# A graph and expert network on one core: shared weights prepared ahead of the second normalisation, shared tiles read on chip, own rows last in an expert's first graph tile

## The chip, the cores and the metric

The kernel runs on one core of a Trainium2 chip. The metric is the device time of one execution in microseconds. The engines run side by side, each through its own instruction queue in order, and wait for each other through semaphores: TensorE (PE: matmul; PEld: its weight loads), VectorE (DVE), ScalarE (ACT), GpSimd (POOL) and SyncE (SP, which here only issues DMAs). GpSimd issues the indirect DMAs, the gathers and scatters by index.

## The reference

All of it is float32 on 1250 rows of 512.

```
xn = layernorm(x)
# graph part: mean over neighbours, 4 experts of 2 layers, each row uses its best 2
gates  = softmax(xn @ gate_W + gate_b);  top_v, top_i = top_k(gates, 2)
layer(h, l) = relu(mean_in(h) @ Wl[e, l] + bl[e, l] + h @ Wr[e, l])
graph  = sum over the 2 chosen e of top_v * layer(layer(xn, 0), 1)
x = x + graph + linear_attention(xn)
# feed-forward: 1 shared and 16 routed experts, each row uses its best 3
xf = layernorm(x)
affinity = sigmoid(xf @ gate_w.T);  sel = top_k(affinity + bias, 3)
swiglu(g, u) = silu(g) * u
out = shared_expert(xf) + sum over sel of gating * routed_expert(xf)
return x + out
```

## The kernel before

**Tiles.** Rows stand in NT = 10 tiles of 128 (the last has 98). Products that need more than the fast matmul's precision are split: every operand has a high part (written by ScalarE) and a low part (the remainder, written by VectorE), and three matmuls replace one (high by high, high by low, low by high). So each operand costs a ScalarE and then a VectorE pass before TensorE may use it.

**Graph part.** For each of the four experts, layer one runs over all ten tiles (`first_layer`, line 1696). Its rows leave in two forms: GH and GL stay on chip for the sums over neighbours, and `tr` is stored to the DRAM tensor `hidden` by SP (line 438). Layer two runs only for the rows that chose this expert, in `chosen_tile`s of 128 such rows, some five or six in each expert, 21 in all. A chosen tile needs two gathers by row index, both issued by GpSimd:
- the rows of the count matrix, `arow <- counts` (`row_counts`, line 621). TensorE transposes them in ten pieces (`counts_back`, line 1723), ScalarE and VectorE copy them to `conv` (lines 828 and 1255), and they weigh GH and GL in the sum over neighbours (`summed`, line 1639). They are gathered and transposed one tile ahead: tile g prepares the counts of tile g + 1.
- the tile's own layer-one rows, `own <- hidden` (line 647), transposed (line 1757) and split into `owt` (lines 867 and 1300). These wait in an expert's first tile until the last layer-one rows are stored (`t_out`).

TensorE's order in a chosen tile is: `summed`; transposes of own rows; the previous tile's `summed_product` (not in the first tile); transposes of the sum (`agr`, line 1763); `counts_back` for the next tile; `own_product` (line 1703). GpSimd's order is: own gather, then the next tile's counts, then the output add of the previous tile. In the first tile of an expert GpSimd waits for the stores before it loads its registers, makes its index and gathers. After layer one SP loads the next expert's 2 MB of first weights, and after the last expert the 3 MB of the shared feed-forward weights into `raw`.

**Between the parts.** When the last graph rows are added to the output in DRAM, SP loads the rows back into X (line 463) and only then the gate weights and bias (lines 467 and 468). VectorE computes statistics (line 978) and writes normalised rows into XR (line 993). TensorE's queue: gate weight transposes (line 1775), three weight blocks of four transposes (line 1780), and then a loop over 12 steps with one more weight block, the four transposes of one row tile (line 1808) and the router's logits of the tile before (line 1488). ScalarE and VectorE split the weight blocks in the same loop (lines 909 and 1327). XR has 16 more columns for gates, slots and the row number; all of it is written to the DRAM tensor `slots` (line 472), from which tile after tile is read back into `xg`.

**Shared and routed tiles.** A feed-forward `tile` has 24 matmuls for gate and up, the transposes of the next tile's rows (line 1817), 12 matmuls for the down product of the previous tile (both at line 1834), and the transposes of `hid`. The first ten tiles belong to the shared expert: three are written out, since VectorE does the routing behind them, six run in a loop, and the last also splits the first routed expert's weights. VectorE's `gates` takes the gate and row number of a tile from `xg`. GpSimd adds each tile's y to the output by index (line 703) and, once the slots are known, scatters the rows to `slots` behind these adds (30 scatters at line 712). SP reads the next row tile (`next_rows`, line 492) and, between the fifth and the sixth, issues the first routed expert's weights (line 480).

The order of all this is written out by hand; nothing plans it.

Of the kernel before, what the change touches and what calls it, by code (L numbers as in the profile page):

```python
# [23 lines left out]
ACT = mybir.ActivationFunctionType  # L24
# [56 lines left out]
def program(nc, x, src, dst, gate_w, gate_b, wl, bl, wr, w_qkv, w_out, b_out, ffn_gate, ffn_bias,  # L81
# [193 lines left out]
    def sem(name):  # L275
# [16 lines left out]
        "fill_made", "f_consts", "f_filled", "f_small", "f_placed", "f_shared", "fgt_pe", "fgt_done",  # L292
# [53 lines left out]

    def bank4(b):
        return B[b][:, :].rearrange("p (k n) -> p k n", k=KD)
# [4 lines left out]
    def experts(eng, tile, between=lambda i: None):  # L353
# [23 lines left out]
    def _(sp):  # L377
# [89 lines left out]
        sp.dma_start(fg_raw[:, :], ffn_gate).then_inc(S["f_small"], 16)  # L467
        sp.dma_start(fb[:, :], ffn_bias.partition_broadcast(P)).then_inc(S["f_small"], 16)

        sp.wait_ge(S["xn_done"], 2 * NT)  # L470
        sp.wait_ge(S["f_consts"], 1)
        sp.dma_start(slots[0:NP, :].rearrange("(t p) c -> p t c", p=P), XR[:, :, :]).then_inc(S["f_shared"], 16)
# [9 lines left out]
        sp.wait_ge(S["f_shared"], 16)  # L482
        sp.dma_start(xg[:, :], slots[0:P, :]).then_inc(S["xg_in"], 16)
        tile_no = sp.alloc_register("sp_tile")
        sp.reg_mov(tile_no, 0)

        def next_rows():

            g = sp.snap(tile_no, min_val=0, max_val=TILES - 1)
# [38 lines left out]
    def _(pool):  # L528
# [128 lines left out]
        for e in range(GE):  # L657
            for t in t_out:
                pool.wait_ge(t, (e + 2) * 16 * NT // 2)
            _, n = tiles_of(pool, e)  # L660
            g = tiles_before(pool, count, e)
            chosen_tile(g, g * 3 + 2)
            pool.reg_add(count, count, 1)
            with pool.If(n > 1):
                with pool.Fori(1, n):
                    g = pool.snap(count, min_val=e + 1, max_val=GTILES - GE + e)
                    chosen_tile(g, g * 3 + 1)
# [28 lines left out]
        pool.wait_ge(S["f_shared"], 16)  # L696
# [47 lines left out]
    def _(act):  # L744
# [115 lines left out]

        def chosen_tile(g, first):
# [4 lines left out]
            act.wait_ge(S["owt_pe"], g + 2)  # L866
            act.activation(owt[0][:, :, :], bank4(4), ACT.Relu).then_inc(S["owt_h"], 1)  # L867
            act.wait_ge(S["agt_pe"], g + 1)
            act.activation(agt[0][:, :, :], bank4(3), ACT.Copy).then_inc(S["agt_h"], 1)
            counts_high(g + 1)  # L870

        count = tile_counter(act, "act_chosen")
        for e in range(GE):
# [8 lines left out]
            if e == 0:  # L882
                counts_high(0)
# [7 lines left out]

        act.wait_ge(S["var_done"], 2)
# [7 lines left out]
        for q in range(WB):  # L900
            if q >= 2:
                logits_out(q - 2)
            if 1 <= q <= NT:
                act.wait_ge(S["xt_pe"], NT + q)
                act.activation(xft[(q - 1) % 2][:, :, :], bank4((q - 1) % 2), ACT.Copy).then_inc(S["xt_done"], 1)

            act.wait_ge(S["prep_pe"], q + 1)
            dest = GUW[0][:, 0, :, cols(q)] if q < GU // P else DNW[0][:, 0, :, cols(q - GU // P)]
            act.activation(dest, bank4(PREP_BANKS[q % PRING]), ACT.Copy).then_inc(S["prep_h"], 1)
# [21 lines left out]
        def tile(e, first):  # L931
# [32 lines left out]
    def _(dve):  # L964
# [309 lines left out]
        for e in range(GE):  # L1274
# [19 lines left out]
            if e == 0:  # L1294
                counts_rest(0)

            def chosen_tile(g, first):
# [8 lines left out]
                counts_rest(g + 1)  # L1306
# [17 lines left out]
        normalise(XR, 1)  # L1324

# [3 lines left out]
        dve.wait_ge(S["fgt_pe"], 1)  # L1329
        dve.tensor_copy(fgT[:, :, :], B[2][:, 0:KD * NE].rearrange("p (k e) -> p k e", e=NE)).then_inc(S["fgt_done"], 1)  # L1330
        for q in range(WB):
            dve.wait_ge(S["prep_h"], q + 1)
            pair = [w[:, 0, :, cols(q)] for w in GUW] if q < GU // P else [w[:, 0, :, cols(q - GU // P)] for w in DNW]
            low_part(pair[1], pair[0], bank4(PREP_BANKS[q % PRING]), "prep_l")
        STEPS = 8

        def gates(n, c):
# [4 lines left out]
            dve.wait_ge(S["xg_in"], n * 16)  # L1342
# [3 lines left out]
            step(4, dve.tensor_copy(meta[:, 0, 1:2], xg[:, TCOL:TCOL + 1]))  # L1346
            step(5, dve.scalar_tensor_tensor(gprod[:, :], xg[:, SCOL:SCOL + 4], slot[:, 0:1], xg[:, GCOL:GCOL + 4],
# [10 lines left out]
        gates(1, 0)  # L1358
# [4 lines left out]
        def tile(e, first):  # L1363
# [25 lines left out]
            gates(g + 2, g * STEPS + STEPS)  # L1389
# [27 lines left out]
        def count_picks():  # L1417
# [5 lines left out]
            dve.wait_ge(S["f_shared"], 16)  # L1423
# [49 lines left out]
        gates(g + 1, g * STEPS + STEPS - 1)  # L1473
# [3 lines left out]
    def _(pe):  # L1477
# [240 lines left out]

        def counts_back(g):
# [7 lines left out]
        for e in range(GE):  # L1727
# [5 lines left out]
            if e == 0:  # L1733
                pe.wait_ge(S["ar_made"], NT)
                counts_back(0)

            def chosen_tile(g, first):
# [21 lines left out]
                if not first:  # L1759
                    summed_product(g - 1, e)  # L1760
# [4 lines left out]
                counts_back(g + 1)  # L1765
# [5 lines left out]
        wait_first(pe, "cv_h", last_tile + 2)  # L1771
        wait_first(pe, "cv_d", last_tile + 2)
        pe.wait_ge(S["f_small"], 32)
        for k in range(KD):
            last = pe.transpose(B[2][:, k * NE:(k + 1) * NE], fg_raw[:, cols(k)], ident[0:NE, 0:NE])
        last.then_inc(S["fgt_pe"], 1)
# [23 lines left out]
        for q in range(PRING - 1):  # L1800
            shared_block(q)
        for q in range(WB):
            if q + PRING - 1 < WB:
                shared_block(q + PRING - 1)
# [5 lines left out]
            if 1 <= q <= NT:  # L1810
# [9 lines left out]
        transpose_rows(1)  # L1820
# [5 lines left out]
        pe.reg_mov(tile_no, 0)  # L1826
        previous = pe.alloc_register("pe_previous")
# [91 lines left out]
```

## Time and profile before

| | |
|---|---|
| median of 3 runs | 1407.52 us (1406.91 to 1412.51) |
| the profiled execution | 1409.96 us, its span 1408.2 us |
| mean granted TensorE clock | 0.948 of full speed |
| busy: PE, PEld, DVE, ACT, POOL | 91%, 70%, 50%, 30%, 18% |
| chain of waits by engine | PE 73%, DMA 10%, DVE 7%, issue 5%, POOL 1%, ACT 1% |
| of it: own gathers, counts' gathers | 3%, 1% |
| of it: row tiles read from `slots` | 2% |
| of it: weight block transposes (line 1780), logits and other plain products (line 1488) | 3%, 14% |

The span runs from the first instruction to the last; a busy share is an average over stages with different limits. The chain of waits is followed back from the last instruction to what released each one, so its shares say what the end hung on. "issue" is time in which an engine waited for nothing that the profile shows. The granted clock is that of TensorE; 0.50 is 1.2 GHz and 1.00 is 2.4 GHz. In timelines a matmul's end is modelled, and x4 is four instructions shown as one line; what stands in square brackets is the engine's idle time before it and what ended it.

### The profile page before, as it was taken

What the parts mean: (1) busy time and instruction counts of PE and PEld (TensorE: products, weight loads), DVE (VectorE), ACT (ScalarE), POOL (GpSimd) and SP (SyncE); (2) the same over time, 40 slices, a digit from 0 to 9 for tenths busy, and PEclk for the clock granted to TensorE, in tenths of its full rate; (3) what the DMA queues carried; (4) which work ended last, traced back from release to release, by engine and by line L of the source; (5) the groups of instructions that cost most, each with busy time, mean ns of one, the idle gap of its engine ahead of it and who ended that gap; (6) DMA issues with size and microseconds to landing.
All of it is one profiled execution on the core that took longest, in us unless ns stands there. A gap on an engine that the chain in (4) does not pass through costs nothing.

```text
span 1408.2 us, 20357 instructions
## 1 busy us (share of the span) xinstructions
PE 1283.1 (91%) x6004; PEld 986.8 (70%) x6005; DVE 710.6 (50%) x1884; ACT 427.8 (30%) x760; POOL 249.7 (18%) x295
## 2 busy tenths in 40 slices
PE   5699999989999998999899977598999999999995
PEld 4354453778777886887778866476787887887783
DVE  5797765746453363245313522555464455436552
ACT  2022223235243243224322412231252244225431
POOL 2300000304102102310232012102721111111111
PEclk8699996999999998999999999799999999999998
DMA  9500000063423414342344143414873345336522
GB/s 353 204 1 1 1 31 0 1 211 118 142 93 108 136 53 150 87 131 75 125 101 131 53 150 83 159 35 133 247 235 68 59 135 136 60 61 186 166 48 35
DMA packets 74544, 151.31 MB, mean 107 GB/s; under 512 B 11730, under 2 KB 12464, under 8 KB 74484
## 3 DMA queue, kind: packets, MB, share of 16 engines
q1 hardware_dynamic: 56948, 104.80, 21.9%
q0 software_dynamic: 17536, 45.77, 14.9%
q8 instruction: 30, 0.49, 0.1%
q14 instruction: 30, 0.25, 0.1%
HBM read 89.18 MB, written 61.37 MB: 107 GB/s over the span
## 4 chain that ended last, share of the span: by engine, by line
PE 73%; DMA 10%; DVE 7%; issue 5%; POOL 1%; ACT 1%; POOLq 1%; DVEq 0%; SPq 0%; ACTq 0%
PE B L1834 21%; PE B L1696 16%; PE B L1488 14%; PE B L1703 6%; PE B L1639 5%; DMA own<-hidden,idxO 3%; PE B L1780 3%; PE B L1531 2%; DMA xg<-slots 2%; PE B L1817 1%; DMA arow<-counts,idxA 1%; DMA out_rows<-y,y_tok 1%; PE B L1876 1%; PE B L1723 1%; PE B L1621 1%
## 5 line engine op out<-in xcount | busy, mean ns | idle before, releaser
L1834 PE MATMUL B<-GUWH,xtH 128*128 (+1 forms) x344 | 145.0, 422 | 1.0 <-DVE xtL L1327 0.9
L703 POOL DMA_INDIRECT out_rows<-y,y_tok x44 | 68.6, 1558 | 390.7 <-ACT y L929 380.7
L1834 PE MATMUL B<-GUWL,xtH 128*128 (+1 forms) x344 | 136.4, 397 | 0.0
L1834 PE MATMUL B<-GUWH,xtL 128*128 (+1 forms) x344 | 136.2, 396 | 0.0
L1300 DVE SCALAR_TENSOR_TENSOR owtL<-B,owtH 128x512 fp32r<-128x512 f32 x21 | 14.5, 692 | 151.9 <-ACT owtH L867 151.9
L1075 DVE TENSOR_SCALAR key<-iota_key,keyT,neg_win 128x320 bf16<-128x320 int16 x240 | 87.1, 363 | 0.0
L1639 PE MATMUL B<-GH,conv 128*128 128x512 f32 x210 | 82.7, 394 | 2.5 <-ACT conv L828 2.5
L1639 PE MATMUL B<-GL,conv 128*128 128x512 f32 x210 | 82.7, 394 | 0.0
L1834 PE MATMUL B<-DNWH,htH 128*128 x176 | 76.0, 432 | 1.7 <-DVE htL L1327 1.7
L1834 PEld LDWEIGHTS B<-GUWH,xtL 128*128 128x128 f32 x344 | 65.0, 189 | 15.7
L1834 PEld LDWEIGHTS B<-GUWH,xtH 128*128 128x128 f32 x344 | 65.1, 189 | 13.4 <-issue 1.2
L1284 DVE TENSOR_TENSOR tr<-B,b 128x512 f32<-128x512 f32 x40 | 27.7, 691 | 91.6 <-PE B L1696 90.4
L1074 DVE TENSOR_SCALAR low<-iota_low,lowT 128x128 bf16<-128x128 int16 x240 | 61.6, 257 | 22.9 <-PE B L1531 21.7
L1834 PEld LDWEIGHTS B<-GUWL,xtH 128*128 128x128 f32 x344 | 65.3, 190 | 11.2
L1780 PE MATMUL B<-ident,raw 128*128 128x128 f32 x432 | 67.2, 281 | 5.9 <-DVE GUWL L1327 4.3
L822 ACT ACTIVATE hsXH<-XT 128x512 fp32r<-128x512 f32 x40 | 25.3, 632 | 151.0 <-PE B L1696 149.1
L1488 PE MATMUL B<-WQKV,XT 128*128 128x512 f32 x160 | 70.3, 592 | 0.0
L1834 PE MATMUL B<-DNWL,htH 128*128 x176 | 70.3, 399 | 0.0
L1780 PEld LDWEIGHTS B<-ident,raw 128*128 128x128 f32 x432 | 54.3, 145 | 22.5 <-issue 5.1
L1834 PE MATMUL B<-DNWH,htL 128*128 x176 | 70.0, 398 | 0.0
L929 ACT ACTIVATE y<-B,y_gate 128x512 f32<-128x512 f32 x44 | 30.3, 688 | 128.8 <-PE B L1834 91.0
L1696 PE MATMUL B<-W1H,hsXH 128*128 128x512 f32 x160 | 63.2, 395 | 1.2 <-DVE hsAL L1175 1.1
(357 smaller groups left out, 2898.4 us busy)
## 6 DMA issues: line engine op xcount, KB each, us to landing
raw<-in_L_ffn_expert_gate_up SPq DMA_DIRECT2D x16, 1024.0 KB, 5.3
xg<-slots SPq DMA_DIRECT2D x44, 264.0 KB, 2.7
slots<-fill SPq DMA_DIRECT2D x5, 2112.0 KB, 19.5
hidden<-tr SPq DMA_DIRECT2D x40, 256.0 KB, 2.0
raw<-in_L_ffn_expert_down SPq DMA_DIRECT2D x8, 1024.0 KB, 5.7
counts<-astage SPq DMA_DIRECT2D x10, 648.0 KB, 3.0
W1R<-in_L_gnn_Wr SPq DMA_DIRECT2D x4, 1024.0 KB, 5.6
W1R<-in_L_gnn_Wl SPq DMA_DIRECT2D x4, 1024.0 KB, 7.9
```

The lines of the kernel that those rows point to most:

```text
L703: pool.indirect_dma_start(out=out, out_offset=bass.IndirectOffsetOnAxis(ap=y_tok[:, 0:1], axis=0), in_=y[:, :], in_offset=None, compute_op ...
L929: act.activation(y[:, :], B[5][:, :], ACT.Copy, scale=y_gate[:, 0:1]).then_inc(S["y_done"], 1)
L1074: dve.tensor_scalar(low1[:, slot, v, :], iota_low[:, :], lowT[:, tile_col], None, ALU.is_equal)
L1075: return dve.tensor_scalar(key1[:, slot, v, :], iota_key[:, :], keyT[:, tile_col], neg_win[:, window], ALU.subtract, ALU.is_equal)
L1284: dve.tensor_tensor(tr[i % 2][:, :], B[2 - i % 2][:, :], b1[:, :], ALU.add).then_inc(S["t_done"], 1)
L1488: last = pe.matmul(bank, a, b, start=start and n == 0, stop=stop and n == len(todo) - 1)
L1531: last = pe.matmul(b, low1[:, lo_h, v, :], key1[:, lo_h, v, :], start=v == 0, stop=v == VISITS - 1)
L1639: last = pe.matmul(bank, counts[:, a, :], part[:, a, :], start=not begun and a == 0 and m == 0, stop=stop and a == NT - 1 and m == 1, skip ...
L1696: last = pe.matmul(B[2 - i % 2][:, :], rows[2 * (k // KD) + a][:, k % KD, :], W1[b][:, k, :], start=k == 0 and n == 0, stop=k == K2 - 1 an ...
L1703: last = pe.matmul(B[0][:, :], rows[a][:, k, :], W2[b][:, k0 + k, :], start=not begun and k == 0 and n == 0, stop=begun and k == KD - 1 an ...
L1780: last = pe.transpose(B[PREP_BANKS[q % PRING]][:, cols(k)], raw[:, q, cols(k)], ident[:, :])
L1834: last = pe.matmul(bank, rows[a][:, k, :], weights[b](k), start=k == 0 and n == 0, stop=k == KD - 1 and n == 2)
```

## The change

Three edits. In an expert's first graph tile (not in the others) own rows come last: GpSimd gathers the next counts first, and makes the own index before it waits for the stores; TensorE, ScalarE and VectorE handle the next counts before the sum's transposes, and own rows after them. The very first counts are transposed inside layer one, after its tile 7, instead of behind it. In the feed-forward, the gate weights are loaded before the rows, all 12 shared weight blocks are transposed and split before VectorE's statistics begin, and the row loop holds only row transposes and logits. The shared tiles take their rows from XR on chip: the write of XR to `slots`, ten reads of `xg` and the waits for them go; the nine shared tiles before the last are all written out, and routed tiles count their row reads in a register of their own. SP then issues the first routed expert's weights as soon as the slots are known.

```
 def experts(eng, tile, between=lambda i: None):
-        for i in range(SHARED_APART):
-            tile(0, False)
-            between(i)
-        with eng.Fori(SHARED_APART, NT - 1):
-            tile(0, False)
+        for i in range(NT - 1):
+            tile(0, False, i + 1)
+            if i < SHARED_APART:
+                between(i)
 ... SyncE
         made = tiles_made(sp)
+        wait_first(sp, "pr_pe", made)
+        sp.dma_start(fg_raw[:, :], ffn_gate).then_inc(S["f_small"], 16)
+        sp.dma_start(fb[:, :], ffn_bias.partition_broadcast(P)).then_inc(S["f_small"], 16)
...
-        sp.dma_start(slots[0:NP, :].rearrange("(t p) c -> p t c", p=P), XR[:, :, :]).then_inc(S["f_shared"], 16)
...
-        sp.dma_start(xg[:, :], slots[0:P, :]).then_inc(S["xg_in"], 16)
...
-        for i in range(NT):
-            if i == SHARED_APART + 2:
-                sp.wait_ge(S["f_slots"], 1)
-                chosen = expert_at(0)
-                for r in range(WB // RB):
-                    sp.wait_ge(S["prep_pe"], (r + 1) * RB)
-                    raw_blocks(chosen, r)
-            if i == NT - 1:
-                sp.wait_ge(S["f_placed"], 16 * NT * TOPK)
-            next_rows()
+        sp.wait_ge(S["f_slots"], 1)
+        chosen = expert_at(0)
+        for r in range(WB // RB):
+            sp.wait_ge(S["prep_pe"], (r + 1) * RB)
+            raw_blocks(chosen, r)
+        sp.wait_ge(S["f_placed"], 16 * NT * TOPK)
+        next_rows()
 ... GpSimd
-        def chosen_tile(g, taken):
+        def own_rows(g, taken, stored=None):
             wait_first(pool, "owt_pe", g + 1)
             take(1, g)
+            if stored is not None:
+                for t in t_out:
+                    pool.wait_ge(t, stored)
             wait_first(pool, "g_idx", taken)
             pool.indirect_dma_start(
                 out=own[:, :], out_offset=None, in_=hidden,
                 in_offset=bass.IndirectOffsetOnAxis(ap=idx[1][:, 0:1], axis=0)).then_inc(S["ow_in"], 16)
+        def next_counts(g, taken):
             pool.wait_ge(S["cv_pe"], g + 1)
             wait_first(pool, "meta_ok", g + 1)
             take(0, g + 1)
-            wait_first(pool, "g_idx", taken + 1)
+            wait_first(pool, "g_idx", taken)
             row_counts()
...
-            for t in t_out:
-                pool.wait_ge(t, (e + 2) * 16 * NT // 2)
...
-            chosen_tile(g, g * 3 + 2)
+            next_counts(g, g * 3 + 2)
+            own_rows(g, g * 3 + 3, (e + 2) * 16 * NT // 2)
 ... TensorE, and ScalarE and VectorE alike
-            if e == 0:
-                pe.wait_ge(S["ar_made"], NT)
-                counts_back(0)
+                if i == NT - 3 and e == 0:
+                    pe.wait_ge(S["ar_made"], NT)
+                    counts_back(0)
...
-                pe.wait_ge(S["ow_in"], g * 16 + 16)
-                for k in range(KD):
-                    last = pe.transpose(B[4][:, cols(k)], own[:, cols(k)], ident[:, :])
-                last.then_inc(S["owt_pe"], 1)
-                if not first:
+                if first:
+                    counts_back(g + 1)
+                else:
+                    own_transposed(g)
                     summed_product(g - 1, e)
                 pe.wait_ge(S["ag2_s"], g + 2)
                 for k in range(KD):
                     last = pe.transpose(B[3][:, cols(k)], agr[:, cols(k)], ident[:, :])
                 last.then_inc(S["agt_pe"], 1)
-                counts_back(g + 1)
+                if first:
+                    own_transposed(g)
+                else:
+                    counts_back(g + 1)
                 own_product(g, e, first)
 ... TensorE between the parts; ScalarE and VectorE do their part of all blocks ahead of the square root and normalise(XR, 1)
-        for q in range(PRING - 1):
+        for q in range(WB):
             shared_block(q)
-        for q in range(WB):
-            if q + PRING - 1 < WB:
-                shared_block(q + PRING - 1)
+        pe.wait_ge(S["f_small"], 32)
+        for k in range(KD):
+            last = pe.transpose(B[2][:, k * NE:(k + 1) * NE], fg_raw[:, cols(k)], ident[0:NE, 0:NE])
+        last.then_inc(S["fgt_pe"], 1)
+        for q in range(NT + 1):
             if q < NT:
                 pe.wait_ge(S["xn_done"], NT + q + 1)
                 for k in range(KD):
                     last = pe.transpose(B[q % 2][:, cols(k)], XR[:, q, cols(k)], ident[:, :])
                 last.then_inc(S["xt_pe"], 1)
-            if 1 <= q <= NT:
+            if q >= 1:
                 logits(q - 1)
 ... shared rows on TensorE; gates() on VectorE takes XR[:, shared] in place of xg in the same way
-        def transpose_rows(n):
-            pe.wait_ge(S["xg_in"], n * 16)
+        def transpose_rows(n, shared=None):
+            if shared is None:
+                pe.wait_ge(S["xg_in"], n * 16)
             for k in range(KD):
-                last = pe.transpose(B[2][:, cols(k)], xg[:, cols(k)], ident[:, :])
+                rows = xg[:, cols(k)] if shared is None else XR[:, shared, cols(k)]
+                last = pe.transpose(B[2][:, cols(k)], rows, ident[:, :])
             last.then_inc(S["xt_tpe"], 1)
```

## Rows read from the trace of the kernel before

**Rows 1.** Chain of waits, second expert's first tile: start us, us, what

```profile
528.54 0.02 POOLq L659
...
531.06 0.06 POOL own L647
...
533.13 5.59 DMA arow<-counts,idxA
```

**Rows 2.** Timeline of TensorE, first tiles of the first, second and fourth expert

```profile
414.87 1.25 PE L1723 MATMUL B<-ident,arow 128*128 128x128 f32 x10
...
425.93 0.66 PE L1757 MATMUL B<-ident,own 128*128 128x128 f32 x4 [0.95 <-DMA own<-hidden,idxO]
...
428.76 0.48 PE L1703 MATMUL B<-W2H,owtH 128*128 128x512 f32 x1
...
536.42 1.11 PE L1757 MATMUL B<-ident,own 128*128 128x128 f32 x4 [6.28 <-DMA own<-hidden,idxO]
...
540.82 0.78 PE L1703 MATMUL B<-W2H,owtH 128*128 128x512 f32 x1
...
825.00 1.11 PE L1757 MATMUL B<-ident,own 128*128 128x128 f32 x4 [7.71 <-DMA own<-hidden,idxO]
...
829.33 0.47 PE L1703 MATMUL B<-W2H,owtH 128*128 128x512 f32 x1
```

**Rows 3.** Timeline of TensorE between the parts

```profile
889.91 0.60 PE L1775 MATMUL B<-ident,fg_raw 16*128 16x16 f32 x4 [18.04 <-DMA fb<-in_L_ffn_expert_bias]
...
896.31 0.66 PE L1808 MATMUL B<-ident,XR 128*128 128x128 f32 x4 [2.18 <-DVE XR L993]
...
917.59 0.60 PE L1808 MATMUL B<-ident,XR 128*128 128x128 f32 x4
...
919.10 0.66 PE L1808 MATMUL B<-ident,XR 128*128 128x128 f32 x4
...
925.08 0.50 PE L1834 MATMUL B<-GUWH,xtH 128*128 128x512 f32 x1 [0.85 <-DVE xtL L1327]
```

**Rows 4.** Timeline of VectorE: first statistics, two low parts, last routing step

```profile
884.54 1.88 DVE L978 BATCH_NORM_STATS2 stats<-X 128x6 f32<-128x512 f32 x3 [11.06 <-DMA X<-out_rows]
...
900.41 1.27 DVE L1327 TENSOR_TENSOR GUWL<-B,GUWH 128x512 fp32r<-128x512 f32 x2
...
967.09 0.18 DVE L1465 CAST sl_u<-sl 128x30 uint32<-128x30 f32 x1
```

**Rows 5.** Timeline of TensorE, shared tile 5

```profile
989.24 0.66 PE L1817 MATMUL B<-ident,xg 128*128 128x128 f32 x4 [2.63 <-DMA xg<-slots]
```

**Rows 6.** The tile `own` alone: its 21 gathers

```profile
DMA to landing us min/median/max: 3.3/3.6/6.7
```

**Rows 7.** Timeline of ScalarE, second expert's first tile

```profile
537.57 0.60 ACT L867 ACTIVATE owtH<-B 128x512 fp32r<-128x512 f32 x1 [6.71 <-PE B L1757]
```

**Rows 8.** Groups of instructions on the page: busy us, mean ns, idle before

```profile
L1300 DVE SCALAR_TENSOR_TENSOR owtL<-B,owtH 128x512 fp32r<-128x512 f32 x21 | 14.5, 692 | 151.9 <-ACT owtH L867 151.9
```

**Rows 9.** Busy time by stretch: length, engines (instructions), granted clock, DMA share, GB/s

```profile
532.50:542.50 10.00, 5.70 (x22) 5.01 (x23) 2.06 (x5) 2.50 (x5) 2.34 (x4) 0.50 0.56 205
989.20:993.00 3.80, 3.76 (x12) 3.11 (x13) 1.35 (x6) 0.60 (x1) 2.90 (x3) 0.57 0.95 249
```

**Rows 10.** Timeline of SyncE: routed weights, first routed rows

```profile
972.79 0.95 SPq L480 DMA_DIRECT2D raw<-in_L_ffn_expert_gate_up  x2
...
1027.50 0.33 SPq L492 DMA_DIRECT2D xg<-slots  x1
```

**Rows 11.** Chain of waits, shared tiles: an output add, the first routed rows' transposes

```profile
972.86 9.85 DMA out_rows<-y,y_tok
...
1031.63 0.44 PE B L1817 x4
```

**Rows 12.** Waits: engine and line, released by: us in total, times, longest

```profile
PEld B L1780 <- issue: 5.1, 3, 4.5
...
PEld B L1696 <- issue: 1.8, 2, 1.3
```

More of the change, by code:

```diff
@@ L898, in logits_out @@
             act.activation(lgT[:, cols(i)], B[5][0:NE, 0:P], ACT.Copy).then_inc(S["f_lgdone"], 1)
[L900 to L909 removed]
+        for i in range(NT):
+            act.wait_ge(S["xt_pe"], NT + i + 1)
+            act.activation(xft[i % 2][:, :, :], bank4(i % 2), ACT.Copy).then_inc(S["xt_done"], 1)
+            if i >= 1:
+                logits_out(i - 1)
+        logits_out(NT - 1)
         act.wait_ge(S["xt_tpe"], 1)
@@ L929, in rows, with tile @@
             act.activation(y[:, :], B[5][:, :], ACT.Copy, scale=y_gate[:, 0:1]).then_inc(S["y_done"], 1)
-        def tile(e, first):
+        def tile(e, first, shared_next=None):
             g = act.snap(tile_no, min_val=0, max_val=TILES - 1)
@@ L1293, in _, with own_low @@
                     w2_low(e, k)
-            if e == 0:
-                counts_rest(0)
-            def chosen_tile(g, first):
+                if i == NT - 3 and e == 0:
+                    counts_rest(0)
+            def own_low(g):
                 dve.wait_ge(S["owt_h"], g + 1)
@@ L1301, in chosen_tile @@
                                          op0=ALU.max, op1=ALU.subtract).then_inc(S["owt_l"], 1)
-                if not first:
+            def chosen_tile(g, first):
+                if first:
+                    counts_rest(g + 1)
+                else:
+                    own_low(g)
                     epilogue(g - 1, e)
@@ L1305, in chosen_tile @@
                 rest(agt[1][:, :, :], bank4(3), agt[0][:, :, :]).then_inc(S["agt_l"], 1)
-                counts_rest(g + 1)
+                if first:
+                    own_low(g)
+                else:
+                    counts_rest(g + 1)
                 if first and e == 0:
@@ L1334, in _, with gates, row @@
             low_part(pair[1], pair[0], bank4(PREP_BANKS[q % PRING]), "prep_l")
+        dve.wait_ge(S["fgt_pe"], 1)
+        dve.tensor_copy(fgT[:, :, :], B[2][:, 0:KD * NE].rearrange("p (k e) -> p k e", e=NE)).then_inc(S["fgt_done"], 1)
+        normalise(XR, 1)
         STEPS = 8
-        def gates(n, c):
+        def gates(n, c, shared=None):
+            def row(c0, c1):
+                return xg[:, c0:c1] if shared is None else XR[:, shared, c0:c1]
             def step(k, ins):
@@ L1361, in _, with tile @@
         dve.reg_mov(tile_no, 0)
-        def tile(e, first):
+        routed = dve.alloc_register("dve_routed")
+        dve.reg_mov(routed, 0)
+        def tile(e, first, shared_next=None):
             g = dve.snap(tile_no, min_val=0, max_val=TILES - 1)
@@ L1388, in tile @@
             dve.wait_ge(S["y_done"], g + 1)
-            gates(g + 2, g * STEPS + STEPS)
+            gates(routed_tile(dve, routed) if shared_next is None else 0, g * STEPS + STEPS, shared_next)
             blocks(8)
@@ L1717, in summed_product, with own_transposed @@
             second_layer(agt, KD, True).then_inc(S["pr_pe"], 1)
+        def own_transposed(g):
+            pe.wait_ge(S["ow_in"], g * 16 + 16)
+            for k in range(KD):
+                last = pe.transpose(B[4][:, cols(k)], own[:, cols(k)], ident[:, :])
+            last.then_inc(S["owt_pe"], 1)
         def counts_back(g):
@@ L1764, in chosen_tile @@
                 last.then_inc(S["agt_pe"], 1)
-                counts_back(g + 1)
+                if first:
+                    own_transposed(g)
+                else:
+                    counts_back(g + 1)
                 own_product(g, e, first)
@@ L1798, in shared_block @@
             weight_block(q)
-        for q in range(PRING - 1):
-            shared_block(q)
-        for q in range(WB):
-            if q + PRING - 1 < WB:
-                shared_block(q + PRING - 1)
+        wait_first(pe, "cv_h", last_tile + 2)
+        wait_first(pe, "cv_d", last_tile + 2)
+        with pe.If(long > 0):
+            wait_first(pe, "cv_l", last_tile + 2)
+        for q in range(WB):
+            shared_block(q)
+        pe.wait_ge(S["f_small"], 32)
+        for k in range(KD):
+            last = pe.transpose(B[2][:, k * NE:(k + 1) * NE], fg_raw[:, cols(k)], ident[0:NE, 0:NE])
+        last.then_inc(S["fgt_pe"], 1)
+        for q in range(NT + 1):
             if q < NT:
@@ L1826, in _ @@
         pe.reg_mov(tile_no, 0)
+        routed = pe.alloc_register("pe_routed")
+        pe.reg_mov(routed, 0)
         previous = pe.alloc_register("pe_previous")
@@ L1847, in down, with tile @@
             after(KD - 1)
-        def tile(e, first):
+        def tile(e, first, shared_next=None):
             g = pe.snap(tile_no, min_val=0, max_val=TILES - 1)
@@ L1869, in tile @@
             pe.wait_ge(S["ht_l"], g + 1)
-            transpose_rows(g + 2)
+            transpose_rows(routed_tile(pe, routed) if shared_next is None else 0, shared_next)
             down(g, lambda k: block(2 * KD + k))
```

62 lines of the change are left out of this document (29 added, 33 removed).

## The prediction, made before the result was known

> **What bounds the kernel now.** I read the page's shares first, then the chain of waits, then timelines per engine where the chain leaves TensorE. TensorE is busy 91% of the span and carries 73% of the chain; the rest of the chain is mostly DMA (10%) and VectorE (7%). So only those places count where TensorE stands still or runs at half clock. The change touches three.
>
> First, each of the four graph experts has a first chosen tile, in which TensorE multiplies counts, then waits for the gather of the tile's own rows. In the second expert GpSimd wakes at 528.54, when the last layer-one rows are stored, but issues that gather only at 531.06 and the one of the counts at 533.13, which lands at 538.72 [rows 1]. TensorE stands 6.28 us before the own rows, and the own product starts at 540.82; in the fourth expert it stands 7.71 us and the product starts at 829.33 [rows 2]. The third repeats the second.
>
> Second, between graph and feed-forward TensorE stands 18.04 us until 889.91, prepares four weight blocks, and does the other eight among the row transposes; the first shared product starts at 925.08 [rows 3]. VectorE idles meanwhile: 11.06 us before the first statistics at 884.54 [rows 4].
>
> Third, in shared tile 5 TensorE stands 2.63 us for a row tile read back from DRAM [rows 5].
>
> **Part 1: own rows last.** POOL's register loads, the index copy and the wait on it are now done before the stored rows arrive, and the counts' gather goes out during layer one, behind nothing that TensorE needs. Of the 2.52 us from wake to issue [rows 1] some 0.4 stay (my choice: the register moves of one indirect DMA), so own rows are issued 2.1 us earlier. They now take 5.36 us from issue (531.06) to TensorE's start (536.42) [rows 1, 2], while 2 MB of next weights are on the way; the median of all own gathers is 3.6, the longest 6.7 [rows 6]. With the 660 KB counts gather no longer in flight I take 0.25 off; bounds are 3.6 and "lands at the same moment as now".
>
> After the landing only a short chain is left: transposes 1.11 at half clock or 0.66 at full, ScalarE's copy 0.60, VectorE's 0.69, hand-offs 0.1: 2.5 or 2.06 us [rows 2, 7, 8]. The counts' transposes and their copies, which lie there now, run in the time in which TensorE stands anyway. By expert:
> - second: 536.42 - 2.35 + 2.5 = 536.6 instead of 540.82 [rows 2]: 4.2 us. The third, with the same pattern, is priced alike.
> - fourth: 825.00 - 2.35 + 2.5 = 825.15 instead of 829.33 [rows 2]: 4.2.
> - first: ten transposes (1.25 us, of which 1.1 before the next matmul can start) move into layer one and push its end back [rows 2]; 425.93 - 2.35 + 1.1 + 2.06 = 426.7 instead of 428.76: 2.0.
>
> Against this stands the clock. From 532.5 to 542.5 it was granted 0.50, after the long stand [rows 9]. TensorE will still stand some 2 us, now directly ahead of the product. At half rate a matmul costs more (the first of the product 0.78 instead of 0.47 [rows 2]; I take 0.2 each for its 12); I assume seven of them, 1.4 us, against about 0.9, 0.9, 0 and 0 now: 3.1 us in all, taking half the case for the first expert. The part is 14.6 - 3.1 = 11.5 us; bounds 2 (own rows land no earlier; only the counts' tail goes) and 20 (3.6 us landings, full clock).
>
> The waits that it adds: POOL holds its next instruction, the own gather, behind the wait for the counts of the tile before, which were used long ago; nothing else is queued there. In the second tile of an expert, own rows are issued 1 us after the first tile's transposes and land (3.6 us [rows 6]) beside 32 matmuls, the first tile's own product and the second's count sums: nothing is late there.
>
> **Part 2: weights ahead of the normalisation.** All 12 blocks move to 872 to 881, where TensorE stands and VectorE idles. VectorE paces them: it is free at 884.54 - 11.06 = 873.5, and two low parts take 1.27 us together [rows 4], so 12 end at 873.5 + 7.6 = 881.1, 3.4 us before the first rows land. The gate weights' two small DMAs now go out before the row loads, which still wait for the last output add, so SP delays nothing. Price nothing; were the cover gone (preparation past 884.5), the statistics would be late by what is over, 0 to 5 us. The chain rows loaded, statistics, square root, first normalised tile is unchanged: the first row transposes start at 896.31 as now [rows 3].
>
> From there one round of a tile without a weight block takes 919.10 - 917.59 = 1.51 us (transposes and logits, TensorE's own time) [rows 3]. Ten rounds 15.1; the first evacuation 0.65, of which 0.5 is covered by the second tile's transposes; half clock at the start, since TensorE has stood from 881 to 896, taken as 2.0 us (four us of work at half rate; now the same slow stretch hits other work); then the transposes of shared tile 0 from on-chip rows 0.66, copies 0.60 and 0.69 and hand-offs 0.2. Sum 17.25 + 2.15 = 19.4: first shared product at 915.7 instead of 925.08. Gain 9.4; bounds 6.5 (longer slow stretch, statistics 1.2 late) and 11.4 (no slow stretch). The write of the normalised rows and their read-back lay beside the weight blocks and cost nothing before; their removal gives nothing here.
>
> **Part 3: shared tiles read on chip.** The stand of 2.63 us ahead of 989.24 goes [rows 5], and the half clock after it: 0.57 granted over 989.2 to 993.0 loses 0.43 x 3.8 = 1.6 us [rows 9]. Together 4.2. SP, no longer held by row reads, issues the first routed expert's 3 MB once slots are known (967.3) instead of at 972.79 [rows 4, 10]. There it left together with an output add that took 9.85 us [rows 11]; it now precedes it by 5 us. GpSimd's scatter behind this add resumes earlier, by about 4 us, and so does TensorE's work. The scatter has to keep up: the first routed rows are read at 1027.50 after the last scatter and used at 1031.63 [rows 10, 11]. I take 0.6 off for a mismatch: 3.6, bounds 0 and 5. Unrolling the shared tiles is priced at nothing (rival C).
>
> **Sum.** 11.5 + 9.4 + 3.6 = 24.5. The profiled execution took 1409.96 (span 1408.2 and 1.8 around it): 1385.5. The median is 2.4 below the profiled execution, so 1383.
>
> **Rivals.**
> A. The own gather stays behind the weight loads. If what lands it is the end of the queued weights, issuing it earlier gives nothing: part 1 is 2 to 4 us, the sum 16, the median 1391.5. For it: 5.36 us with 2 MB of weights and 6.7 with 3 MB [rows 1, 2, 6]. Against it: the counts' gather, issued 2 us behind the own one, is larger and yet lands only 2.3 us after it [rows 1, 2]. The Trainium skill, "DMA: Bandwidth & Descriptors", section "Queues, rings and completion order", says that each DMA engine goes round the queues it has work for, packet by packet. 
> B. GpSimd paces the shared tiles. If the output add stays near 9.85 us, the scatters end as now, TensorE arrives 4 us earlier and waits there with a fresh slow stretch; part 3 gives 0 and the median is 1387. For it: GpSimd's issues follow one another up to 1027. Against: the 3 MB that shared the engines with the add have a 5 us start.
> C. Slower: straight code starves. Six more shared tiles are written out for TensorE, VectorE and ScalarE, and code is fetched while scatters and weights fill the DMA engines. The longest such wait of TensorE in the feed-forward is 4.5 us [rows 12]; with 1.6 for the clock, six tiles give 36 us, 11.5 more than the gains: 1419. It decides from 4.1 us per tile. Against it: the forty layer-one tiles, written out, show two such waits, 1.8 us in all [rows 12]. The Trainium skill, "Runtime: NRT & Kernel Launch", section "Instruction fetch mechanics", has it the other way: fetch runs ahead in straight code and a taken branch breaks it. By that rule unrolling would gain; no stall at the loop's end is visible here, so I give it no gain.
> D. Graph gains are given back: later tiles of an expert wait for gathers of their own, so an earlier first tile would only wait longer in the second. Part 1 gives 2, the sum 15, the median 1392.5. Against: the second tile's gather moves with the first tile's transposes.
>
> **Numbers.** Forecast 0.62, A 0.17, B 0.09, C 0.04, D 0.04, the rest 0.04 for parts that interact unseen. The bounds give gains of 8.5 to 36.4, so 1371 to 1399 holds forecast, A, B and D. A measurement of this kernel can tell 0.5%, 7 us, from no change: faster 0.92, same 0.04, slower 0.04.
>
> **What would show it.** Right: in first tiles the own gather issued within 0.5 us of GpSimd's wake, TensorE's transposes of counts ahead of those of own rows, product starts 4 us earlier behind the last layer-one matmul; no weight transposes after the first statistics, logits rounds near 1.5 us, first shared product near 19.4 us behind the first row transposes; no wait on a row read before the first routed tile. Wrong: own rows landing as late as now behind layer one's end, statistics waiting on low parts, rounds of 2 us, TensorE waiting for the first routed rows, or waits of TensorE for nothing shown in the written-out tiles.

## The result, and the profile after

The changed kernel takes 1397.32 us (median of 4 runs, 1394.48 to 1401.73) against 1408.54 for the kernel before beside it: ratio 0.9905, 95% interval 0.9882 to 0.9928. It is 11.2 us faster, where 24.5 were forecast and 1383 predicted; the time lies near the upper end of the range of 1371 to 1399. The execution whose profile was taken is the slowest of the four, 1401.73 us with a span of 1400.0, so the traces differ by 8.2 us and not by 11.2.

**Part 1, the graph's first tiles.** The last matmul of layer one in the second expert, before and then after, and the rest of TensorE's timeline in its first tile, after:

```profile
525.22 0.39 PE L1696 MATMUL B<-W1H,hsAL 128*128 128x512 f32 x1
```

```profile
529.52 0.39 PE L1717 MATMUL B<-W1H,hsAL 128*128 128x512 f32 x1
...
534.29 1.26 PE L1750 MATMUL B<-ident,arow 128*128 128x128 f32 x10
535.38 0.60 PE L1789 MATMUL B<-ident,agr 128*128 128x128 f32 x4
540.71 1.11 PE L1743 MATMUL B<-ident,own 128*128 128x128 f32 x4 [4.72 <-DMA own<-hidden,idxO]
543.32 0.77 PE L1724 MATMUL B<-W2H,owtH 128*128 128x512 f32 x1 [1.51 <-DVE owtL L1308]
...
548.16 0.59 PE L1724 MATMUL B<-W2H,owtL 128*128 128x512 f32 x1
548.58 0.39 PE L1660 MATMUL B<-GH,conv 128*128 128x512 f32 x1
```

The order is the intended one: counts, sum, own rows, product. But the own rows come 10.8 us behind layer one's end (540.71 against 529.91), as before (536.42 [rows 2] against 525.61). They still end a stand, and the twelve matmuls of the product last from 543.32 to 548.6, 0.43 us each. The chain of waits there, and SyncE's timeline, after (start us, us, what):

```profile
532.85 0.02 POOLq L643
...
533.80 6.86 DMA own<-hidden,idxO
```

```profile
531.03 0.43 SPq L413 DMA_DIRECT2D W1R<-in_L_gnn_Wr  x1
531.51 0.57 SPq L413 DMA_DIRECT2D W1R<-in_L_gnn_Wl  x1
```

GpSimd wakes at 532.85 and issues 0.95 us later, where it took 2.52 [rows 1]. The gather now takes 6.86 us from issue. The page's list of DMA issues (count, KB each, median us to landing) has for the second half of the next weights

```profile
W1R<-in_L_gnn_Wl SPq DMA_DIRECT2D x4, 1024.0 KB, 8.8
```

and of the two loads of this expert alone the trace has

```profile
DMA to landing us min/median/max: 5.7/7.1/8.6
```

531.51 + 8.6 is 540.1, and the own rows land at 533.80 + 6.86 = 540.66. Busy time by stretch (length; engines; granted clock; DMA share; GB/s), after:

```profile
532.00:537.00 5.00, 3.98 (x25) 3.28 (x23) 1.46 (x3) 2.10 (x4) 1.01 (x1) 1.00 0.98 321
537.00:542.00 5.00, 1.11 (x4) 0.71 (x4) 0.69 (x1) 0.30 (x2) 0.00 (x0) 0.63 0.58 222
542.00:549.00 7.00, 5.68 (x14) 4.52 (x15) 5.79 (x11) 4.60 (x9) 2.58 (x4) 0.53 0.43 127
```

The DMA engines are all but full (0.98) in the first stretch and still busy in the second, in which the rows land. The clock falls during the stand and is at its lower level (0.50) for nearly all of the product. Before, the counts' transposes and their copies lay in a part of the slow stretch [rows 2, 9].

**Part 2, between the parts.** TensorE, and below it VectorE, after:

```profile
875.62 1.91 PE L1803 MATMUL B<-ident,raw 128*128 128x128 f32 x16
878.37 4.75 PE L1803 MATMUL B<-ident,raw 128*128 128x128 f32 x32 [0.84 <-DVE GUWL L1342]
...
899.97 1.97 PE L1837 MATMUL B<-ident,XR 128*128 128x128 f32 x8 [16.50 <-DVE XR L1002]
...
906.78 0.66 PE L1837 MATMUL B<-ident,XR 128*128 128x128 f32 x4
...
908.35 0.66 PE L1837 MATMUL B<-ident,XR 128*128 128x128 f32 x4
...
919.79 0.50 PE L1867 MATMUL B<-GUWH,xtH 128*128 128x512 f32 x1 [0.76 <-DVE xtL L1342]
```

```profile
877.54 4.87 DVE L1342 TENSOR_TENSOR GUWL<-B,GUWH 128x512 fp32r<-128x512 f32 x8
882.33 2.47 DVE L1342 TENSOR_TENSOR DNWL<-B,DNWH 128x512 fp32r<-128x512 f32 x4
...
888.40 1.88 DVE L987 BATCH_NORM_STATS2 stats<-X 128x6 f32<-128x512 f32 x3 [3.47 <-DMA X<-out_rows]
```

All 12 blocks stand where TensorE stood, and VectorE is done with them at 884.80 and still idles 3.47 us before the first rows. A round of row transposes and logits is 908.35 - 906.78 = 1.57 us. From the first statistics to the first shared product it is 919.79 - 888.40 = 31.39 us, before 925.08 - 884.54 = 40.54 [rows 3, 4]: 9.15 gained. The statistics themselves start 3.86 us later than before: that is what the graph lost in this execution.

**Part 3, shared tiles.** The chain of waits, GpSimd's and TensorE's timeline, after:

```profile
967.34 8.35 DMA out_rows<-y,y_tok
...
1017.19 3.06 DMA slots<-XR,sl_u
1020.58 3.67 DMA xg<-slots
```

```profile
976.50 0.96 POOL L712 DMA_INDIRECT slots<-XR,sl_u  x1 [3.75 <-DMA out_rows<-y,y_tok]
```

```profile
1024.30 0.66 PE L1848 MATMUL B<-ident,xg 128*128 128x128 f32 x4 [1.86 <-DMA xg<-slots]
```

The stand inside the shared tiles [rows 5] is gone. GpSimd stands 3.75 us for an output add and then issues without a gap; its last scatter, and the read of the first routed rows behind it, end a wait of 1.86 us on TensorE. The first down product behind the read of the second routed row tile, in the chain of waits before and then after:

```profile
1059.24 2.81 PE B L1834 x12
```

```profile
1052.16 2.80 PE B L1867 x12
```

From the first shared product to there it is 132.4 us (919.79 to 1052.16) instead of 134.2 (925.08 [rows 3] to 1059.24): 1.8 gained. The last 1.1 us of the 8.2 between the two traces lie behind it.

### The profile page after: what moved, and what is told of

Read it like the earlier page. It is cut to its first block, busy times and chain, and to the rows that moved or that the text cites. A ratio compares the mean times of both kernels' runs of the same rounds, so it can differ in the third digit from the quotient of the medians.

```text
span 1400.0 us, 20256 instructions
## 1 busy us (share of the span) xinstructions
PE 1285.5 (92%) x6004; PEld 984.1 (70%) x6005; DVE 709.7 (51%) x1884; ACT 428.9 (31%) x760; POOL 251.5 (18%) x295
## 4 chain that ended last, share of the span: by engine, by line
PE 67%; DMA 12%; DVE 7%; issue 7%; POOL 4%; ACT 1%; POOLq 1%; DVEq 1%; SPq 0%; ACTq 0%
PE B L1867 19%; PE B L1717 15%; PE B L1509 15%; PE B L1724 6%; DMA own<-hidden,idxO 5%; PE B L1660 3%; PE B L1803 3%; PE B L1552 2%; DMA xg<-slots 2%; POOL slots L712 1%; POOL chosen_ids L602 1%; PE B L1848 1%; PE B L1743 1%; DMA out_rows<-y,y_tok 1%; PE B L1909 1%
## 5 line engine op out<-in xcount | busy, mean ns | idle before, releaser
L1867 PE MATMUL B<-GUWL,xtH 128*128 (+1 forms) x344 | 136.7, 397 | 0.0
L1308 DVE SCALAR_TENSOR_TENSOR owtL<-B,owtH 128x512 fp32r<-128x512 f32 x21 | 14.5, 692 | 145.3 <-ACT owtH L863 145.3
L1867 PEld LDWEIGHTS B<-GUWH,xtH 128*128 128x128 f32 x344 | 65.2, 190 | 12.6 <-DVE xtL L1342 0.9
L1867 PEld LDWEIGHTS B<-GUWL,xtH 128*128 128x128 f32 x344 | 65.3, 190 | 11.2
```

The source lines that it names most:

```text
L1867: last = pe.matmul(bank, rows[a][:, k, :], weights[b](k), start=k == 0 and n == 0, stop=k == KD - 1 and n == 2)
```

## The experiments

Times are medians; the ratio to the kernel before, run on the same chip, stands with its 95% interval. The table is read from TensorE's timelines of one execution each, in us behind the end of layer one (the modelled end of its last matmul), experts 1 to 4; the last column adds up how far behind it the four products end:

| kernel | own rows at TensorE | own product starts | its twelve matmuls take | product's end, sum of four |
|---|---|---|---|---|
| before | 10.9, 10.8, 10.8, 12.2 | 13.7, 15.2, 14.5, 16.6 | 3.0, 3.9, 3.7, 3.0 | 73.7 |
| changed | 10.7, 10.8, 10.5, 10.6 | 13.3, 13.4, 13.0, 13.2 | 5.5, 5.4, 5.1, 4.9 | 73.9 |
| e1_own_only | 10.6, 10.5, 10.8, 10.6 | 13.2, 13.1, 13.4, 13.3 | 4.5, 4.8, 4.5, 4.7 | 71.6 |
| e2_no_own | 11.6, 10.9, 11.6, 12.4 | 14.6, 15.3, 15.4, 16.7 | 3.0, 3.0, 3.0, 3.8 | 74.8 |
| e3_hold_weights | 7.1, 7.2, 7.1, 7.1 | 9.3, 9.4, 9.2, 9.4 | 4.6, 3.0, 3.0, 4.2 | 52.1 |
| e4_keep_warm | 10.3, 10.8, 10.7, 10.5 | 12.5, 12.9, 12.8, 12.6 | 3.0, 3.0, 3.0, 3.0 | 62.8 |
| e6_hold_half | 8.8, 8.7, 8.5, 7.1 | 10.9, 10.9, 10.7, 9.4 | 4.4, 5.5, 4.6, 4.5 | 60.7 |
| e8_hold_later | 7.1, 7.1, 7.1, 7.1 | 9.3, 9.2, 9.3, 9.3 | 3.0, 4.6, 4.6, 3.0 | 52.2 |
| e10_hold_no_own | 9.8, 8.6, 8.7, 8.7 | 13.6, 14.2, 14.1, 14.1 | 3.0, 4.2, 4.0, 4.3 | 71.5 |

**The edit alone, and the change without it.** e1_own_only is the kernel before with the first-tile hunks of the diff, e2_no_own the changed kernel with these hunks reversed.

> The kernel before with the first-tile edit alone (part 1). Theory 1, drawn from the two traces: issuing the own gather 2 us earlier lands it no earlier, because the next weights' 2 MB are ahead of it, and the own product, now directly behind TensorE's stand, runs at half clock. The trace of the changed kernel has the end of the graph 4.2 us later, so this kernel is slower than before by 2 to 5 us: 1410.5 to 1413.5. Rival, the forecast: the edit gains 11.5 us, 1397, and what is missing was lost elsewhere.

> The changed kernel with the first-tile edit undone (parts 2 and 3 alone). Theory 1: the other two parts carry the whole gain (9.5 + 1.8 and some 1 us at the routed tiles' start) and this is faster than the changed kernel by 2 to 5 us: 1392 to 1395. Rival, the forecast of part 1: it is 11.5 us slower than the changed kernel, 1409. If part 1 is worth nothing either way, 1397.

e1: 1410.68, ratio 0.9994 (0.9976 to 1.0012). e2: 1398.53, ratio 0.991 (0.9876 to 0.9944), against 0.9905 with the edit. e1 is not the 2 to 5 us slower that were expected, nor e2 faster than the changed kernel. So part 1 is worth nothing that can be measured, neither the forecast's 11.5 us nor the loss that I had read from the slowest execution's trace; parts 2 and 3 carry the gain. In both pairs the own rows come 0 to 1.8 us earlier, the product starts 0.5 to 3.5 us earlier and takes up to 2.5 us longer.

**What sets the landing.** e3_hold_weights:

```
             sp.wait_ge(S["l1_pe"], (e + 1) * NT)
+            s, _ = tiles_of(sp, e)
+            sp.wait_ge(S["ow_in"], s * 16 + 16)
             if e + 1 < GE:
                 first_weights(e + 1)
```

> The changed kernel, but SyncE issues the next expert's first weights (behind the last expert the shared weights) only when the own rows of the first tile have landed. Rival A as the cause: the own gather lands 3.5 to 4.2 us after its issue instead of 6.5 to 6.9, the own product starts about 3 us earlier in each of four experts: 12 us, 1385 to 1388. If the gather's own time or GpSimd's issue sets the landing: 6 us or more from issue still, 1397; late weights would then show as waits of ScalarE on them and cost at most a few us.

1385.41, ratio 0.9824 (0.9784 to 0.9864). TensorE's timeline, second expert:

```profile
530.07 0.66 PE L1745 MATMUL B<-ident,own 128*128 128x128 f32 x4 [1.14 <-DMA own<-hidden,idxO]
```

That is 7.2 us behind layer one's end, and own rows come 3.5 us earlier in every expert. So the loads ahead of the gather set its landing, which is rival A's cause. Holding has a price. The waits between the first tiles of the third and the fourth expert (us in total, times, longest) have

```profile
PE B L1791 <- ACT agr L871: 3.7, 1, 3.7
```

```profile
ACT W1H L812 <- DMA W1R<-in_L_gnn_Wl: 10.5, 1, 10.5
```

ScalarE waits for the late weights, and the second tile's sum waits behind it.

e6_hold_half is the same with one of the two 1 MB loads issued ahead of the added wait (`first_weights` takes the numbers of the loads to issue):

```
+            s, _ = tiles_of(sp, e)
             if e + 1 < GE:
-                first_weights(e + 1)
+                first_weights(e + 1, (0,))
+            sp.wait_ge(S["ow_in"], s * 16 + 16)
+            if e + 1 < GE:
+                first_weights(e + 1, (1,))
                 row_bias(b1, e + 1, 0, "b1_in")
```

> The changed kernel, but only the second of the two 1 MB loads of next weights waits for the own rows. Rival A as a matter of bytes ahead: the own rows, at TensorE 10.6 us behind layer one's end with 2 MB ahead and 7.1 with none, come at about 8.9; the half that is already there shortens the later wait of ScalarE on the weights (10.5 us with all held). 1384 to 1390. If any load ahead costs the whole delay: 10.6 as in the changed kernel, 1397 to 1399.

1387.65, ratio 0.9838 (0.9813 to 0.9864), own rows 8.5 to 8.8 behind layer one's end in three experts; behind the fourth's, where all of the shared weights were held, 7.1. The second expert's own gather in the chain of waits, with 1 MB ahead (e6), and with none (e8, below):

```profile
528.65 4.94 DMA own<-hidden,idxO
```

```profile
523.42 3.30 DMA own<-hidden,idxO
```

With 2 MB it was 6.86: 1.6 and 1.9 us per MB ahead.

**The clock.** e4_keep_warm leaves the landing and fills the stands:

```
+        def keep_warm(n):
+            for m in range(n):
+                pe.matmul(B[0][:, :], GH[:, m % (NT - 1), 0:P], GH[:, m % (NT - 1), :], start=True, stop=True)
...
                 if first:
+                    pe.wait_ge(S["ep_read"], g + 1)
+                    keep_warm(16)
                     own_transposed(g)
+                    keep_warm(5)
```

> The changed kernel with 16 matmuls of no use ahead of the own transposes of each first tile and 5 between these and the own product, in the product's bank before it starts; they stand where TensorE stood 4.6 and 1.5 us. Clock theory: with no stand the granted clock stays at 1.0, the twelve matmuls of the product take 2.8 us instead of 5.4 and the transposes 0.66 instead of 1.1: 3 us each, 1385 to 1388, with the landing unchanged. Rival: the stand is not what lowers the clock, the product takes 5.4 us still, and the added matmuls cost nothing or up to 1 us each time: 1397 to 1401.

1389.77, ratio 0.9856 (0.9823 to 0.989). TensorE, second expert, and below it the clock by stretch:

```profile
530.82 3.91 PE L1742 MATMUL B<-GH 128*128 128x512 f32 x16
535.75 0.66 PE L1747 MATMUL B<-ident,own 128*128 128x128 f32 x4 [1.02 <-DMA own<-hidden,idxO]
536.16 1.41 PE L1742 MATMUL B<-GH 128*128 128x512 f32 x5
537.91 0.47 PE L1724 MATMUL B<-W2H,owtH 128*128 128x512 f32 x1 [0.34 <-DVE owtL L1308]
...
540.51 0.39 PE L1724 MATMUL B<-W2H,owtL 128*128 128x512 f32 x1
```

```profile
530.00:536.00 6.00, 4.98 (x28) 3.98 (x27) 1.12 (x2) 1.84 (x4) 0.00 (x0) 1.00 0.84 322
536.00:541.00 5.00, 4.66 (x23) 3.58 (x22) 3.79 (x8) 4.56 (x9) 2.58 (x4) 1.00 0.19 57
```

The rows land where they did, the clock stays at 1.00, and the twelve take 3.0 us in all four experts. The time is just above the 1385 to 1388 expected. The stands ahead of the product, now filled, are what cost the four products 2 to 2.5 us each.

**Both, and what holding costs.** e5_hold_warm is e3 with `keep_warm(4)` and `keep_warm(5)`. e8_hold_later is e3 with the conversion of the next weights behind an expert's second tile:

```
+        with eng.If(n > 1):
+            tile(eng.snap(count, min_val=e + 1, max_val=GTILES - GE + e), False)
+            eng.reg_add(count, count, 1)
         between()
-        with eng.If(n > 1):
-            with eng.Fori(1, n):
-                tile(eng.snap(count, min_val=e + 1, max_val=GTILES - GE + e), False)
+        with eng.If(n > 2):
+            with eng.Fori(2, n):
+                tile(eng.snap(count, min_val=e + 2, max_val=GTILES - GE + e), False)
                 eng.reg_add(count, count, 1)
```

> The version that holds the weight loads until the own rows have landed, with 4 matmuls of no use ahead of the own transposes of each first tile and 5 behind them. In the version that only holds, the own product still took 4.6 and 4.2 us in the first and fourth expert and 3.0 in the others. Clock theory: 3.0 in all four and about 3 us less than that version's 1385.4: 1381 to 1384. Rival, the clock is lowered by something that the added matmuls don't fill: products as there, 1385 to 1387.

> The version that holds the weight loads, with the conversion of the next weights on ScalarE and VectorE moved behind an expert's second tile instead of its first. In the version that only holds, ScalarE waits 7.8 to 10.5 us for the weights between the two tiles, the second tile's sums wait behind it (TensorE 1.3 and 3.7 us), and an expert's other tiles take 2 and 5 us longer than in the changed kernel. If that wait is the price of holding, these 7 us come back: 1378 to 1381. Rival, the later tiles are slowed by the weights' traffic itself: 1385 as without the move.

e5: 1384.77, ratio 0.983 (0.9805 to 0.9855): products of 3.0 us in all four as expected, yet no measurable gain on e3; with e3's wait on ScalarE still there, these runs don't tell where 2 to 3 us went. e8: 1377.69, ratio 0.9779 (0.9754 to 0.9804). ScalarE's wait on the weights is gone from the list of waits, and from the end of the third expert's first own product to the end of the fourth's layer one it is 131.0 us instead of e3's 136.7 (changed kernel 132.0). That wait was the price. By the ratios alone the gain over e3 is not clear: the two intervals overlap.

**Was the edit's idea wrong?** e10_hold_no_own is e8 with the first-tile hunks reversed, so that own rows go first again.

> Weights held and converted behind the second tile, but without the first-tile edit: own rows issued after GpSimd's index copy and before the counts, as in the kernel before. Theory: the edit's idea was sound and worth nothing only because the weights set the landing; with these out of the way the 2.1 us of earlier issue and the 2 us of counts' tail appear, and this is 8 to 14 us slower than the version with the edit (1377.7): 1386 to 1392, with the own product 12 to 13 us behind layer one's end instead of 9.3. Rival: the order of the gathers is worth nothing in any case, and this comes within 3 us of 1377.7.

1397.25, ratio 0.9893 (0.9872 to 0.9914). TensorE, second expert:

```profile
532.50 1.12 PE L1760 MATMUL B<-ident,own 128*128 128x128 f32 x4 [4.12 <-DMA own<-hidden,idxO]
533.41 1.06 PE L1766 MATMUL B<-ident,agr 128*128 128x128 f32 x4
535.98 2.40 PE L1726 MATMUL B<-ident,arow 128*128 128x128 f32 x10 [1.51 <-DMA arow<-counts,idxA]
538.03 0.78 PE L1706 MATMUL B<-W2H,owtH 128*128 128x512 f32 x1
```

Now the counts' gather ends the wait, and the product starts 14.2 us behind layer one's end. By the ratios e10 is 16 us slower than e8, where 8 to 14 were expected; by the table's sums it is 19. The four ratios belong together: neither edit nor holding 0.991, the edit alone 0.9905, holding alone 0.9893, both 0.9779 (the last two with the later conversion). With the edit alone the own rows still land with the weights; with holding alone the counts' gather lands last. The pair with the later conversion is worth 18 us, and without it (e3's 0.9824) 12; no run has the later conversion by itself.

**GpSimd's pace in the shared tiles.** e7_hold_raw:

```
         sp.wait_ge(S["f_slots"], 1)
+        sp.wait_ge(S["y_added"], SHARED_APART * 16 + 16)
         chosen = expert_at(0)
```

> The changed kernel, but SyncE issues the first routed expert's 3 MB only when the output add that GpSimd waits on before it goes on scattering (8.35 us in the changed kernel) has landed. If these 3 MB stretch the add (rival B's cause): it lands in 3 to 4.5 us, the scatters end some 4 us earlier and TensorE's 1.86 us wait for the first routed rows goes: 1.9 us faster, 1395.5, to be read from the trace rather than from the time. If the add's own length or the three scatters behind it set it: 8 us still, no change. If the weights now come too late: waits of TensorE on them in the last shared tile, up to 10 us slower.

1399.36, ratio 0.9926 (0.9902 to 0.995). GpSimd's and SyncE's timelines:

```profile
965.75 1.55 POOL L704 DMA_INDIRECT out_rows<-y,y_tok  x1 [13.02 <-ACT y L939]
```

```profile
971.74 1.00 SPq L480 DMA_DIRECT2D raw<-in_L_ffn_expert_gate_up  x2
```

SyncE has seen the spared add land by 971.74, within 6 us instead of 8.35, and GpSimd no longer waits for it at all. But the next one, which now goes out with the weights, takes its place in the chain:

```profile
975.30 8.46 DMA out_rows<-y,y_tok
```

and TensorE waits for the first routed rows all but as long, 1.46 us instead of 1.86:

```profile
1022.48 0.66 PE L1849 MATMUL B<-ident,xg 128*128 128x128 f32 x4 [1.46 <-DMA xg<-slots]
```

The 3 MB do stretch the add that they travel beside; moving them only chooses another add, and the forecast gain of 1.9 us does not come.

**The best version.** e9_best is e8 with `keep_warm(4)` and `keep_warm(5)`.

> The changed kernel with the next weights held until the own rows have landed, their conversion behind the second tile, and 4 and 5 matmuls of no use in the two short stands. Clock theory: the two of four own products that still took 4.6 us without the added matmuls take 3.0, 3 us less than that version's 1377.7: 1373 to 1376. If the added matmuls only move the half clock elsewhere, or the four executions differ by more: 1377 to 1379, with products of 3.0 us in the trace.

1376.33 (6 runs, 1370.02 to 1381.16), ratio 0.9746 (0.9719 to 0.9773): faster than both kernels, about 35 us ahead of before and, by the ratios, some 22 ahead of the changed one. The time is just above the 1373 to 1376 expected. All four products take 3.0 us. Against e8's 0.9779 the two intervals just overlap, so a gain of the added matmuls is likely here but not shown.

## Why the prediction was right and wrong

**Direction and range** were right, and parts 2 and 3 carry them: 9.15 us for part 2 against 9.4, 1.8 for part 3 against 3.6. That the time still lies in the range is owed to its width, since the largest of the three terms came to nothing. Of part 2 each item came out: rounds of 1.57 us (1.51 forecast), first shared product 19.8 us behind the first row transposes (19.4), no wait of the statistics on low parts. VectorE was done with these at 884.8 instead of 881.1; the cover of 3.4 us is the same only because the rows were as late. In e2, where the graph is as before, part 2 gives 8.1 by its trace.

**Part 3** was sized too high. The stand and its slow clock went, but the output add fell from 9.85 us [rows 11] to 8.35 only, GpSimd's scatters ended late, and 1.86 us of a new wait followed. This is rival B in part. My reason against it was that the 3 MB have a 5 us start. They had 4.4 (they left at 962.95, the add at 967.34), and it was not enough. The last of the three loads was issued at 964.11; the list of DMA issues of this stretch has

```profile
raw<-in_L_ffn_expert_down SPq DMA_DIRECT2D x1, 1024.0 KB, 14.2
```

so it landed at 978.3, behind the add. An add with these loads still on the way took 8.4 us here and in e7.

**Part 1 failed, and with it the time.** The step that failed is the landing: "so own rows are issued 2.1 us earlier" and with that earlier at TensorE by 2.35. The issue moved nearly as said (0.95 us from wake where 0.4 was forecast, so 1.6 us earlier). The landing didn't: 10.8 us behind layer one's end as before in the second expert, 0.2 to 0.3 earlier in the first and third, 1.7 in the fourth; the sum is 2.2 us instead of 9.4. Rival A had the mechanism, and e3 and e6 show it in three doses. I gave it 0.17 for a poor reason: that the counts' gather, issued 2 us behind the own one, landed 2.3 us after it, would hold as well if both land only when the weights are through. The row that speaks was the issue itself: 5.36 us with 2 MB ahead against a median of 3.6 [rows 1, 2, 6]. The Trainium skill, "DMA: Bandwidth & Descriptors", section "Queues, rings and completion order", has each DMA engine alternate between queues by the packet. I read from it that an earlier issue lands earlier; the rows don't bear that reading out. The gather with 2 MB ahead was ready 0.6 us after these by the figures above. No run shows the arbitration itself, so whether the loads go first or share the engines with the gather stays open.

**The clock term was mis-sized too.** "Seven of them, 1.4 us" per product: nearly all twelve ran at half clock, and the product took 4.9 to 5.5 us. Against before the four cost 7.3 us more, where I had put 3.1. TensorE stood 4.4 to 4.7 us ahead of the own transposes in the four experts, not the 2 that I had assumed from an earlier landing. e4 shows the cause by removing it. The tail after the landing, 2.5 to 2.6 us, was as forecast (2.1 to 2.5).

So in the trace of the changed kernel the four product starts gained 7.1 us and the products lost 7.3. Later tiles wait 3.3 us for own rows instead of 1.8, which is rival D at a small size. The rest of the 3.86 by which the statistics are late lies in layer one of the first expert, which ends 2.0 us later. Of that 1.0 is the transposes moved into it (1.1 forecast), and 1.75 is a stand that the trace of before does not have, less 0.7 by which layer one began earlier:

```profile
372.09 0.47 PE L1717 MATMUL B<-W1H,hsXH 128*128 128x512 f32 x1 [1.75 <-DVE hsAL L1184]
```

e2's trace has this stand too, 1.56 us, so it is not the edit's; what makes it is not shown.

**Rival C** did not occur: TensorE's matmuls have no wait for nothing shown in the written-out tiles, and the longest such wait of its weight loads there is 0.7 us.

**Open:** why e4's first tiles, whose products end 11 us earlier in the trace, give 7.5 us in the median, and why e5 gains nothing on e3.

## What to carry to other kernels

When a gather's time from issue is well above the median of its kind, look at what was issued just ahead of it, on any queue: its landing, not the gather's issue, may be the term to move. Two transfers that end the same wait have to be moved together, and an experiment on one alone can say that it is worth nothing, as both did here. Work put directly behind a stand of TensorE can pay for the stand twice, as the product did (4.9 to 5.5 us instead of 3.0), so either leave the cheap transposes there or fill the stand.

## What the runs showed of the hardware

A 256 KB gather by index took 3.3, 4.9 and 6.9 us with 0, 1 and 2 MB of plain loads issued shortly ahead of it on another queue, and an output add 8.35 to 8.5 us beside 3 MB, and within 6 when these were held back. After a stand of 4.7 us and a further one of 1.5, twelve matmuls ran at 0.43 us each, the granted clock being 0.53 over the stretch; with both stands nearly filled by matmuls of no use it stayed at 1.00 and they ran at 0.23.
